# A convolution and patch-FFT network on one core: all passes written out, pairs of steps from the first dw on, inverse and dw alternating

## The chip, the cores and the metric

The kernel runs on one core of a Trainium2 chip. The metric is the device time of one execution in microseconds (us); the number of record is the median of several runs. A profile of one further execution is read for the reasons.

## The reference, cut to what matters

The input x has 16 images of 32 channels and 96 x 96 pixels. Two residual stages follow each other:

```python
x = x + conv9x9(group_norm(x), gaussian_taps(l0_weight)) + l0_bias     # 32 -> 32 channels
h = conv1x1(group_norm(x), w_in, b_in)                                 # 32 -> 64 channels
f = rfft2(h in patches of 8 x 8) * fft1
f = gelu(real and imaginary parts) * fft2
h = irfft2(f)                                                          # back to pixels
h = gelu(depthwise_conv7x7(h, w_dw) + b_dw)                            # 64 channels
x = x + conv1x1(h, w_out, b_out)                                       # 64 -> 32 channels
```

## The kernel before, in words

The program is written out by hand for five engines. Each engine has its own instruction stream, and semaphores join them. It works image by image in passes. Pass `it` does three things at once: the 9 x 9 convolution of image `it` (`conv_part`, line 890), the patch-FFT stage of image `it - 1` (called spectral here), and the last 1 x 1 projection with the store of image `it - 2`. There are 18 passes, 0 to 17; passes 1 to 15 have both convolution and spectral work.

A pass has 40 steps. The convolution has 324 matmuls per image, which `CONV_TO` deals out over the steps as filling between the spectral work. The 64 channels of the spectral stage are 16 groups of four, named m = 0 to 15 here. A group goes through this chain:

- **forward** (TensorE, line 930) makes the spectrum of group m in step 18 + m;
- VectorE scales it (line 738), ScalarE takes the gelu (line 508), GpSimd weighs it (line 431);
- **inverse** (TensorE, line 943) brings group m back to pixels in step 20 + m;
- VectorE copies the even half to z (line 750, `to_z`), ScalarE the odd half (line 494, `odd_to_z`);
- SyncE issues six DMAs for every two groups that copy the borders from z to zside (line 360, the side copies); the 8 relay DMAs of line 326, two quarters of an image that is handed on, stand in the same queue at step 24;
- **dw** (TensorE, line 961), the depthwise convolution as matmuls on z and zside, comes for group m in step 24 + m;
- ScalarE takes the last gelu into pix (line 501, `gelu_pixels`), which frees the bank of PSUM that dw of group m + 2 needs.

ScalarE also rounds the next input of the convolution (x_hi, line 478, `split_high`), in step 33 two of them for the image that follows. These wait for GpSimd's xt (line 415), and GpSimd makes it only after it has weighed group 15.

Visits of TensorE to the spectral work come in two forms. `taken(n, conv)` says which. A single step puts one visit into the middle of its share of the convolution. A pair (an even step n and n + 1) puts one visit behind the whole convolution of step n and does the work of both steps in it. Before, pairs begin at `IDFT_STEP` (20). So "pair 34" means steps 34 and 35, with inverse of groups 14 and 15 and dw of groups 10 and 11.

The functions `one_pass` of SyncE, ScalarE and VectorE run passes 3 to 14 in a hardware loop (`Fori`) of six rounds with two passes each. GpSimd loops over passes 1 to 14. In a loop the values that a wait compares with sit in registers and are worked out by register instructions. TensorE's passes are written out already.

Of the kernel before, what the change touches and what calls it, by code (L numbers as in the profile page):

```python
# [22 lines left out]
B, C, H, W = 16, 32, 96, 96  # L23
# [49 lines left out]
WIN_STEP, DFT_STEP, IDFT_STEP, DW_STEP = 9, 18, 20, 24  # L73
# [11 lines left out]
def finished(n):  # L85

    return range(CONV_TO[n] // MACS, CONV_TO[n + 1] // MACS)


def taken(n, conv):  # L90

    if not conv or n < IDFT_STEP:
        return (n,)
    return () if n % 2 else (n, n + 1)

# [19 lines left out]
def build(nc, x, l0_weight, l0_bias, w_in, b_in, fft1, fft2, dw_taps, b_dw, w_out, b_out,  # L115
          c_dft, c_idft, c_ident, c_group, c_grid, out):
    ctx = ExitStack()
    with ctx:
# [164 lines left out]
        def _(sp):  # L283
# [89 lines left out]
            one_pass(0, 0, 0, True, True, False, False)  # L373
            one_pass(1, 1, 1, True, True, True, False)
            one_pass(2, 0, 1, True, True, True, True)
            with sp.Fori(0, B // 2 - 2) as pair:
                one_pass(2 * pair + 3, 1, pair + 2, True, True, True, True)
                one_pass(2 * pair + 4, 0, pair + 2, True, True, True, True)
            one_pass(B - 1, 1, B // 2, True, False, True, True)
            one_pass(B, 0, B // 2, False, False, True, True)  # L380
            one_pass(B + 1, 1, B // 2, False, False, False, True)
# [3 lines left out]
        def _(pool):  # L385
# [72 lines left out]
                transform(0, a)  # L458
                split_low(0, a)
            one_pass(0, True, True, False)  # L460
            with pool.Fori(1, B - 1) as it:
                one_pass(it, True, True, True)
            one_pass(B - 1, True, False, True)
            one_pass(B, False, False, True)
# [1 line left out]
        @block.scalar  # L466
        def _(act):

            act.wait_ge(setup_dve, 6)
            nc.scalar.activation(small[:, 2, :], small[:, 0, :], ACT.Sin).then_inc(setup_act, 1)  # L470
            nc.scalar.activation(small[:, 3, :], small[:, 1, :], ACT.Sin).then_inc(setup_act, 1)
            act.wait_ge(setup_dve, 29)
            nc.scalar.activation(gauss, gtmp, ACT.Exp, scale=-0.5).then_inc(setup_act, 1)
            def split_high(i, a, first):
                wait_xt(act, i, a)
                if not first:
                    act.wait_ge(conv_done, ACCS * i + a + 1 - PARTS)
                nc.scalar.activation(x_hi[:, a % PARTS, :, PAD9:PAD9 + W], xt[:, a % 2, :, :], ACT.Copy).then_inc(hi_ready, 1)  # L478

            def turned_copy(i, u):  # L480

                act.wait_ge(turn_done, UNITS * i + u + 1)
                if u >= 2:
                    act.wait_ge(out_done, UNITS * i + u - 1)
                nc.scalar.activation(turned[:, u % 2].rearrange("p e m -> p (e m)"), two_ps[u % 2][:, :], ACT.Copy).then_inc(turn_ready, 1)  # L485

            def odd_to_z(last, m):

                if 0 <= m < GROUPS:
                    act.wait_ge(idft_done, GROUPS * last + m + 1)  # L490
                    if m >= ZRING:
                        act.wait_ge(dw_done, GROUPS * last + m - ZRING + 1)
                    for to, pixels in halo_parts(m, 1):
                        nc.scalar.activation(to, pixels, ACT.Copy).then_inc(z_odd, 1)  # L494

            def gelu_pixels(last, m):

                if 0 <= m < GROUPS:
                    act.wait_ge(dw_done, GROUPS * last + m + 1)
                    for a in range(2):  # L500
                        nc.scalar.activation(pix[:, 2 * m + a, :], dw_ps[m % 2][:, NPATCH * a:NPATCH * (a + 1)], ACT.Gelu,  # L501
                                             bias=bdw_col[:, 2 * m + a:2 * m + a + 1]).then_inc(gelu2, 1)

            def gelu_spectrum(last, m):

                if 0 <= m < GROUPS:
                    act.wait_ge(scaled, 2 * GROUPS * last + 2 * (m + 1))
                    nc.scalar.activation(spectrum[0:NFR, m % YRING], spectrum[0:NFR, m % YRING], ACT.Gelu).then_inc(gelu1, 1)  # L508

            def one_pass(it, parity, seen, conv, prep, spectral, output):  # L510
                last = it - 1
                for n in range(STEPS):
                    if output and n < UNITS:
                        turned_copy(it - 2, n)
                    r = n - XBN_STEP
                    if spectral and 0 <= r < BR:

                        if r == 0:
                            act.wait_ge(norm2, it)
                            act.wait_ge(relayed[1 - parity], RELAYS * seen)  # L520
                        nc.scalar.activation(xbn[:, r].rearrange("p c (y x) -> p y c x", y=PATCH),
                                             xb[:, 1 - parity, PATCH * r:PATCH * (r + 1), :].rearrange("p y (c x) -> p y c x", c=PC),
                                             ACT.Identity, bias=gn2[:, 7:8], scale=gn2[:, 6:7]).then_inc(xbn_ready, 1)
                    steps = taken(n, conv) if spectral else ()
                    if len(steps) < 2:
                        for step in steps:
                            odd_to_z(last, step - IDFT_STEP)
                            gelu_pixels(last, step - DW_STEP)
                            gelu_spectrum(last, step - DFT_STEP)
                    for i, a in ahead(it, n, conv, prep):  # L530
                        split_high(i, a, isinstance(i, int) and i == 0 and a < PARTS)
                    if len(steps) == 2:
                        gelu_spectrum(last, n - DFT_STEP)
                        odd_to_z(last, n - IDFT_STEP)
                        odd_to_z(last, n + 1 - IDFT_STEP)
                        gelu_pixels(last, n - DW_STEP)
                        gelu_pixels(last, n + 1 - DW_STEP)
                        gelu_spectrum(last, n + 1 - DFT_STEP)

            act.wait_ge(zeroed, 7)  # L540
            act.wait_ge(gauss_ready, 1)
            for q, b, yo, tap in toep_shares["act"]:
                nc.scalar.activation(toep[q, (2, 0, 3)[b], :, C * yo:C * yo + C], tap_row(q, tap), ACT.Copy).then_inc(toep_copied, 1)
            for j, (source, scale) in enumerate(toep_parts):
                if j < AHEAD - 1:
                    split_high(0, j, True)
                act.wait_ge(combined, min(j + 1, 4))
                if j >= 4:
                    act.wait_ge(toep_copied, len(toep_blocks))
                nc.scalar.activation(taps_hi[:, j], source, ACT.Copy, scale=scale).then_inc(rounded, 1)  # L550
            split_high(0, AHEAD - 1, True)
            act.wait_ge(const_loads, CONSTS)
            for q in range(BANDS):
                nc.scalar.activation(win[C * q:C * q + C, :, q], win_in[C * q:C * q + C, :], ACT.Copy).then_inc(win_laid, 1)
            one_pass(0, 0, 0, True, True, False, False)
            one_pass(1, 1, 1, True, True, True, False)
            one_pass(2, 0, 1, True, True, True, True)
            with act.Fori(0, B // 2 - 2) as pair:
                one_pass(2 * pair + 3, 1, pair + 2, True, True, True, True)
                one_pass(2 * pair + 4, 0, pair + 2, True, True, True, True)  # L560
            one_pass(B - 1, 1, B // 2, True, False, True, True)
            one_pass(B, 0, B // 2, False, False, True, True)
            one_pass(B + 1, 1, B // 2, False, False, False, True)

        @block.vector
        def _(dve):
# [185 lines left out]
            def one_pass(it, parity, seen, conv, prep, spectral, output):  # L752
                last = it - 1
                if spectral:
                    group_mean(gn2, st2, bn2, BN_N * it, mean2)
                for n in range(STEPS):
# [14 lines left out]
                    steps = taken(n, conv) if spectral else ()  # L771
# [10 lines left out]
                    if prep and n == STATS_STEP + 8:  # L782
                        group_norm(gn1, it + 1, rstd1, norm1)
                        dve.wait_ge(norm1, it + 2)
                    for a in (finished(n - 1) if conv and 0 < n <= IDFT_STEP else ()):
                        add_product(it, parity, a, 1)
                    for i, a in ahead(it, n, conv, prep):
                        if a % PARTS >= POOL_PARTS:
# [2 lines left out]
                        lean(i, s)  # L791
                    for a in (finished(n) if conv else ()):
                        add_product(it, parity, a, 0)
                        if n >= IDFT_STEP:
                            add_product(it, parity, a, 1)
                    for i, s in new_chunks(it, n, conv, prep):
                        normalise(i, parity if i is it else 1 - parity, s)
# [57 lines left out]
            one_pass(0, 0, 0, True, True, False, False)  # L855
            one_pass(1, 1, 1, True, True, True, False)
            one_pass(2, 0, 1, True, True, True, True)
            with dve.Fori(0, B // 2 - 2) as pair:
                one_pass(2 * pair + 3, 1, pair + 2, True, True, True, True)
                one_pass(2 * pair + 4, 0, pair + 2, True, True, True, True)  # L860
            one_pass(B - 1, 1, B // 2, True, False, True, True)
            one_pass(B, 0, B // 2, False, False, True, True)
            one_pass(B + 1, 1, B // 2, False, False, False, True)
# [2 lines left out]
        def _(pe):  # L866
# [99 lines left out]
            def one_pass(it, first, conv, prep, spectral, output):  # L966
                last = it - 1
                for n in range(STEPS):
# [24 lines left out]
                        forward(last, n)  # L993
                    for step in steps:
                        inverse(last, step)
                    for step in steps:
                        depthwise(last, step)
                    if len(steps) == 2:
                        forward(last, n + 1)
# [103 lines left out]
```

## Time and profile before

| what | value |
|---|---|
| runs | 3, median 1796.45 us (1791.68 to 1802.48) |
| the profiled execution | 1796.12 us, of which 1793.9 us span |
| TensorE matmul busy | 1674.5 us, 93% of the span |
| TensorE weight load busy | 1448.4 us, 81% |
| VectorE, ScalarE, GpSimd busy | 66%, 47%, 35% |
| granted TensorE clock, mean | 0.989 of 2.4 GHz |

The sum of the prediction is made against the profiled execution, 1796.12 us. Matmuls overlap, so the busy share of TensorE says little; the starts of its instructions in the timeline say where it stood still. Times of the timeline count from the start of the span.

### The profile page before, as it was taken

To read this page: it belongs to the slowest core of one execution; us is meant where nothing else is said; L and a number is where in the kernel's file an instruction comes from. 1 tells how busy PE (TensorE), PEld (TensorE's weight loads), DVE (VectorE), ACT (ScalarE), POOL (GpSimd) and SP (SyncE) were. 2 spreads that over 40 slices of the span, in tenths; PEclk is the share of its full clock that TensorE was granted. 3 is DMA by queue.
4 is the path that set the end of the run, shared out by engine and by line. 5 is a ranking of instruction groups with operands and counts; after the bars stand their busy time and mean duration, and the time that the engine had idled before them with its cause. 6 is when DMAs were issued, how large, how long until landed. Compare 5 with 4: busy or idle time off the path is not lost.

```text
span 1793.9 us, 39590 instructions
## 1 busy us (share of the span) xinstructions
PE 1674.5 (93%) x14208; PEld 1448.4 (81%) x14208; DVE 1185.2 (66%) x2826; ACT 850.8 (47%) x1963; POOL 622.8 (35%) x683
## 2 busy tenths in 40 slices
PE   0789999999999999999999999999999999999996
PEld 0778888889788888978888888888978888888855
DVE  7758486684857658485775848668485765848472
ACT  3216435363544626445362653536354462645564
POOL 4234243242433424243341424324243342424121
PEclk9899999999999999999999999999999999999989
DMA  7222322334232333422333232233423233322222
GB/s 133 36 44 68 73 67 61 68 87 80 61 71 60 77 67 79 84 59 60 65 79 78 68 73 65 63 69 86 80 62 72 61 74 67 79 55 64 57 72 68
DMA packets 219802, 125.28 MB, mean 70 GB/s; under 512 B 118744, under 2 KB 217432, under 8 KB 217432
## 3 DMA queue, kind: packets, MB, share of 16 engines
q1 hardware_dynamic: 219608, 122.76, 31.5%
q8 instruction: 114, 1.87, 0.5%
q14 instruction: 80, 0.66, 0.1%
HBM read 23.59 MB, written 18.87 MB: 24 GB/s over the span
## 4 chain that ended last, share of the span: by engine, by line
PE 31%; issue 29%; POOL 19%; DVE 11%; ACT 4%; SPq 2%; DMA 2%; POOLq 1%; DVEq 0%; ACTq 0%
PE conv_ps L890 12%; POOL yg L431 11%; PE inv_ps L913 6%; PE dw_ps L961 4%; POOL x_lo L424 3%; PE two_ps L903 3%; DVE patches L768 3%; DVE st L583 2%; SPq L360 2%; ACT z L494 2%; PE two_ps L988 2%; POOL xt L415 2%; DMA zside<-z 2%; PE two_ps L930 1%; PE inv_ps L988 1%
## 5 line engine op out<-in xcount | busy, mean ns | idle before, releaser
L890 PE MATMUL conv_ps<-x_hi,taps_lo 128*128 128x288 f32 x1728 | 566.2, 328 | 0.0
L890 PE MATMUL conv_ps<-x_hi,taps_hi 128*128 128x288 f32 x1728 | 529.7, 307 | 21.9 <-DVE taps_lo L833 14.9
L890 PE MATMUL conv_ps<-x_lo,taps_hi 128*128 128x288 f32 x1728 | 530.0, 307 | 0.0
L431 POOL TENSOR_TENSOR yg<-yg,fft_col 80x576 f32<-80x576 f32 x256 | 293.0, 1145 | 487.1 <-ACT yg L508 487.1
L750 DVE COPY z<-inv_ps 64x288 f32<-64x288 f32 (+2 forms) x768 | 332.3, 433 | 58.1 <-PE inv_ps L943 38.2
L890 PEld LDWEIGHTS conv_ps<-x_hi,taps_hi 128*128 128x128 f32 x1728 | 328.5, 190 | 43.9 <-issue 22.9
L890 PEld LDWEIGHTS conv_ps<-x_lo,taps_hi 128*128 128x128 f32 x1728 | 328.5, 190 | 32.2 <-issue 31.4
L890 PEld LDWEIGHTS conv_ps<-x_hi,taps_lo 128*128 128x128 f32 x1728 | 328.3, 190 | 24.8 <-issue 19.1
L508 ACT ACTIVATE yg<-yg 80x576 f32<-80x576 f32 x256 | 175.2, 684 | 298.5 <-DVE yg L738 298.4
L494 ACT ACTIVATE z<-inv_ps 64x288 f32<-64x288 f32 (+2 forms) x768 | 302.6, 394 | 23.9 <-PE inv_ps L943 5.0
L424 POOL TENSOR_TENSOR x_lo<-xt,x_hi 128x288 fp32r<-128x288 f32 x192 | 154.1, 803 | 372.1 <-ACT x_hi L478 372.1
L738 DVE TENSOR_TENSOR yg<-two_ps,fft_col 80x288 f32<-80x288 f32 x512 | 209.2, 448 | 93.8 <-PE two_ps L930 91.0
L478 ACT ACTIVATE x_hi<-xt 128x288 fp32r<-128x288 f32 x192 | 84.7, 442 | 381.6 <-POOL xt L415 263.6
L961 PE MATMUL dw_ps<-z,dw 128*64 128x144 f32 x2048 | 218.5, 289 | 18.0 <-DMA zside<-z 9.3
L961 PE MATMUL dw_ps<-zside,dw 96*64 96x144 f32 x2048 | 216.8, 287 | 0.0
L930 PE MATMUL two_ps<-patches,dft 64*80 64x288 f32 x1024 | 186.9, 442 | 23.8 <-DVE patches L768 22.0
L501 ACT ACTIVATE pix<-dw_ps,bdw_col 128x144 f32<-128x144 f32 x512 | 157.3, 381 | 65.2 <-PE dw_ps L961 62.6
L943 PEld LDWEIGHTS inv_ps<-yg,idft 80*64 80x64 f32 x2048 | 118.6, 138 | 73.3 <-issue 37.3
L943 PE MATMUL inv_ps<-yg,idft 80*64 80x144 f32 x2048 | 165.5, 298 | 7.7 <-POOL yg L431 7.4
L809 DVE SCALAR_TENSOR_TENSOR xb<-inv_ps,bout_col,xb 128x256 f32<-128x256 f32 x144 | 69.7, 484 | 138.9 <-PE inv_ps L913 137.1
L961 PEld LDWEIGHTS dw_ps<-z,dw 128*64 128x64 f32 x2048 | 136.8, 137 | 26.4 <-DMA zside<-z 13.4
L913 PE MATMUL inv_ps<-yg,wout 128*128 128x256 f32 x576 | 149.7, 383 | 3.5 <-ACT yg L485 3.5
(109 smaller groups left out, 1736.8 us busy)
## 6 DMA issues: line engine op xcount, KB each, us to landing
zside<-z SPq DMA_DIRECT2D x768, 78.0 KB, 2.8
x<-in_x_dram SPq DMA_DIRECT2D x64, 288.0 KB, 5.9
xb<-x SPq DMA_DIRECT2D x256, 72.0 KB, 2.1
out_dram<-xb SPq DMA_DIRECT2D x64, 288.0 KB, 4.0
dw<-in_dw_taps_dram SPq DMA_DIRECT2D x4, 1024.0 KB, 15.0
wout<-in_w_out_dram SPq DMA_DIRECT2D x8, 4.0 KB, 2.0
zside<-in_c_grid_dram SPq DMA_DIRECT2D x1, 121.5 KB, 2.1
xb<-in_l_weight_dram SPq DMA_DIRECT2D x4, 12.0 KB, 1.7
```

What stands on the lines that cost most here:

```text
L424: pool.tensor_tensor(x_lo[:, a % PARTS, :, PAD9:PAD9 + W], xt[:, a % 2, :, :], x_hi[:, a % PARTS, :, PAD9:PAD9 + W].bitcast(F32), ALU.subt ...
L431: pool.tensor_tensor(spectrum[0:NFR, m % YRING], spectrum[0:NFR, m % YRING], fft2_col[0:NFR, GC * m:GC * (m + 1)].unsqueeze(2).broadcast_t ...
L494: nc.scalar.activation(to, pixels, ACT.Copy).then_inc(z_odd, 1)
L501: nc.scalar.activation(pix[:, 2 * m + a, :], dw_ps[m % 2][:, NPATCH * a:NPATCH * (a + 1)], ACT.Gelu, bias=bdw_col[:, 2 * m + a:2 * m + a + ...
L508: nc.scalar.activation(spectrum[0:NFR, m % YRING], spectrum[0:NFR, m % YRING], ACT.Gelu).then_inc(gelu1, 1)
L738: v.tensor_tensor(spectrum[0:NFR, m % YRING].rearrange("f c (n p) -> f p c n", p=2)[:, p], two_ps[p][0:NFR, 0:GC * NPOS].rearrange("f (c n ...
L750: v.tensor_copy(to, pixels).then_inc(z_even, 1)
L890: done = mm(conv_ps[a % CONV_BANKS][:, 0:CN], taps[:, j, dx, :], data[:, j, :, dx:dx + W], start=(i == 0), stop=(i == MACS - 1))
L913: done = mm(inv_ps[u % 2][:, 0:UQ * PX], wout[:, c].rearrange("p q o -> p (q o)"), turned[:, u % 2, :, PX * c:PX * (c + 1)].rearrange("p e ...
L930: done = mm(two_ps[p][0:NFR, 0:GC * NPOS], dft[PX * p:PX * (p + 1), 0:NFR], data, start=True, stop=True)
L943: done = mm(inv_ps[m % 2][PX * c:PX * (c + 1), NPATCH * a:NPATCH * (a + 1)], idft[0:NFR, :], spectrum[0:NFR, m % YRING, 2 * a + c, :], sta ...
L961: done = mm(dw_ps[m % 2][PX * c:PX * (c + 1), NPATCH * a:NPATCH * (a + 1)], dw[0:rows, ch, side, :], data.rearrange("p (r c) -> p r c", c= ...
```

## The change

It has three parts. The loops of SyncE, GpSimd, ScalarE and VectorE are written out, so that their waits compare with constants and no branch is left. Pairs begin at step 24 (`DW_STEP`), where the first dw stands, so steps 20 to 23 become four single steps; VectorE then also puts off the second half of an `add_product` by a step up to step 24 instead of 20. Inside a pair TensorE does inverse, dw, inverse, dw in place of inverse, inverse, dw, dw, and ScalarE follows with its copies and gelus in the same order.

```diff
 def taken(n, conv):
-    if not conv or n < IDFT_STEP:
+    if not conv or n < DW_STEP:
         return (n,)
     return () if n % 2 else (n, n + 1)
...
 # SyncE, ScalarE and VectorE
-            with sp.Fori(0, B // 2 - 2) as pair:
-                one_pass(2 * pair + 3, 1, pair + 2, True, True, True, True)
-                one_pass(2 * pair + 4, 0, pair + 2, True, True, True, True)
+            for it in range(3, B - 1):
+                one_pass(it, it % 2, (it + 1) // 2, True, True, True, True)
...
 # GpSimd
-            with pool.Fori(1, B - 1) as it:
+            for it in range(1, B - 1):
                 one_pass(it, True, True, True)
...
 # ScalarE
                     if len(steps) == 2:
                         gelu_spectrum(last, n - DFT_STEP)
-                        odd_to_z(last, n - IDFT_STEP)
-                        odd_to_z(last, n + 1 - IDFT_STEP)
-                        gelu_pixels(last, n - DW_STEP)
-                        gelu_pixels(last, n + 1 - DW_STEP)
+                        for step in steps:
+                            odd_to_z(last, step - IDFT_STEP)
+                            gelu_pixels(last, step - DW_STEP)
                         gelu_spectrum(last, n + 1 - DFT_STEP)
...
 # VectorE
-                    for a in (finished(n - 1) if conv and 0 < n <= IDFT_STEP else ()):
+                    for a in (finished(n - 1) if conv and 0 < n <= DW_STEP else ()):
                         add_product(it, parity, a, 1)
...
-                        if n >= IDFT_STEP:
+                        if n >= DW_STEP:
                             add_product(it, parity, a, 1)
...
 # TensorE
                     for step in steps:
                         inverse(last, step)
-                    for step in steps:
                         depthwise(last, step)
```

TensorE at step 20 of a pass: two_ps is the spectrum of the forward, inv_ps the pixels of the inverse, conv_ps the convolution. Before, the visit of pair 20:

```order
L890 MATMUL conv_ps0<-x_hi,taps_hi 128x288
L930 MATMUL two_ps0<-patches,dft 80x288
L930 MATMUL two_ps1<-patches,dft 80x288
L943 MATMUL inv_ps0<-yg,idft 64x144 x4
L943 MATMUL inv_ps1<-yg,idft 64x144 x4
L930 MATMUL two_ps0<-patches,dft 80x288
L930 MATMUL two_ps1<-patches,dft 80x288
L890 MATMUL conv_ps0<-x_lo,taps_hi 128x288
```

and now, the single visit of step 20:

```order
L886 MATMUL conv_ps1<-x_hi,taps_lo 128x288
L926 MATMUL two_ps0<-patches,dft 80x288
L926 MATMUL two_ps1<-patches,dft 80x288
L939 MATMUL inv_ps0<-yg,idft 64x144 x4
L886 MATMUL conv_ps0<-x_hi,taps_hi 128x288
```

The second forward and the second inverse have moved behind 13 matmuls of the convolution, to a visit of their own in step 21.

TensorE in pair 24, where dw_ps is the output of dw. Before:

```order
L943 MATMUL inv_ps0<-yg,idft 64x144 x4
L943 MATMUL inv_ps1<-yg,idft 64x144 x4
L961 MATMUL dw_ps0<-z,dw 64x144 x2
L961 MATMUL dw_ps0<-zside,dw 64x144 x2
L961 MATMUL dw_ps0<-z,dw 64x144 x2
L961 MATMUL dw_ps0<-zside,dw 64x144 x2
L961 MATMUL dw_ps1<-z,dw 64x144 x2
```

and now:

```order
L939 MATMUL inv_ps0<-yg,idft 64x144 x4
L957 MATMUL dw_ps0<-z,dw 64x144 x2
L957 MATMUL dw_ps0<-zside,dw 64x144 x2
L957 MATMUL dw_ps0<-z,dw 64x144 x2
L957 MATMUL dw_ps0<-zside,dw 64x144 x2
L939 MATMUL inv_ps1<-yg,idft 64x144 x4
L957 MATMUL dw_ps1<-z,dw 64x144 x2
```

The inverse of the odd group has moved behind the dw of the even one.

ScalarE in pair 34, where the copies to z of groups 14 and 15 and the gelus into pix of groups 10 and 11 stand. Before:

```order
L478 ACTIVATE x_hi<-xt 128x3x96
L490 REGISTER_ALU
L494 ACTIVATE z<-inv_ps0 64x2x12x12
L494 ACTIVATE z<-inv_ps0 24x2x11x12
L494 ACTIVATE z<-inv_ps0 32x2x11x12
L490 REGISTER_ALU
L494 ACTIVATE z<-inv_ps1 64x2x12x12
L494 ACTIVATE z<-inv_ps1 24x2x11x12
L494 ACTIVATE z<-inv_ps1 32x2x11x12
L501 ACTIVATE pix<-dw_ps0,bdw_col 128x144 x2
L501 ACTIVATE pix<-dw_ps1,bdw_col 128x144 x2
```

and now:

```order
L477 ACTIVATE x_hi<-xt 128x3x96 x2
L493 ACTIVATE z<-inv_ps0 64x2x12x12
L493 ACTIVATE z<-inv_ps0 24x2x11x12
L493 ACTIVATE z<-inv_ps0 32x2x11x12
L500 ACTIVATE pix<-dw_ps0,bdw_col 128x144 x2
L493 ACTIVATE z<-inv_ps1 64x2x12x12
L493 ACTIVATE z<-inv_ps1 24x2x11x12
L493 ACTIVATE z<-inv_ps1 32x2x11x12
L500 ACTIVATE pix<-dw_ps1,bdw_col 128x144 x2
```

The gelu of group 10 has moved ahead of the copy of group 15, and the register instructions are gone.

## Rows read from the trace of the kernel before

**Rows 1.** Waits: engine, line, waited for: us in total, times, longest us.
```profile
PEld inv_ps L943 <- POOL yg L431: 34.6, 72, 0.8
...
PE dw_ps L961 <- DMA zside<-z: 9.3, 11, 3.0
```

**Rows 2.** Timeline of PE, pair 20, pass 6: start us, us, engine, line, operation.
```profile
671.17 0.30 PE L890 MATMUL conv_ps<-x_hi,taps_lo 128*128 128x288 f32 x1
671.31 0.30 PE L890 MATMUL conv_ps<-x_hi,taps_hi 128*128 128x288 f32 x1
671.54 0.72 PE L930 MATMUL two_ps<-patches,dft 64*80 64x288 f32 x4
672.18 1.20 PE L943 MATMUL inv_ps<-yg,idft 80*64 80x144 f32 x16
673.31 0.72 PE L930 MATMUL two_ps<-patches,dft 64*80 64x288 f32 x4
673.96 0.41 PE L890 MATMUL conv_ps<-x_lo,taps_hi 128*128 128x288 f32 x1
674.20 0.30 PE L890 MATMUL conv_ps<-x_hi,taps_lo 128*128 128x288 f32 x1
```

**Rows 3.** Timeline of PE, pass 6: pair 24 (684), pair 32 (713).
```profile
684.22 1.44 PE L943 MATMUL inv_ps<-yg,idft 80*64 80x144 f32 x16
685.49 0.42 PE L961 MATMUL dw_ps<-z,dw 128*64 128x144 f32 x4
...
713.67 1.20 PE L943 MATMUL inv_ps<-yg,idft 80*64 80x144 f32 x16
714.70 0.42 PE L961 MATMUL dw_ps<-z,dw 128*64 128x144 f32 x4
...
715.69 0.42 PE L961 MATMUL dw_ps<-z,dw 128*64 128x144 f32 x4
...
716.78 0.71 PE L930 MATMUL two_ps<-patches,dft 64*80 64x288 f32 x4
```

**Rows 4.** Timeline of PE, ACT and SP's queue (SPq), pairs 34 to 38, pass 6.
```profile
721.65 0.71 PE L943 MATMUL inv_ps<-yg,idft 80*64 80x144 f32 x8 [0.45 <-POOL yg L431]
...
725.12 2.49 ACT L494 ACTIVATE z<-inv_ps 64x288 f32<-64x288 f32 x6
727.64 1.20 ACT L501 ACTIVATE pix<-dw_ps,bdw_col 128x144 f32<-128x144 f32 x4
...
727.68 3.79 SPq L360 DMA_DIRECT2D zside<-z  x6
...
728.43 0.47 PE L961 MATMUL dw_ps<-z,dw 128*64 128x144 f32 x4 [0.63 <-ACT pix L501]
...
733.87 0.47 PE L961 MATMUL dw_ps<-z,dw 128*64 128x144 f32 x4
```

**Rows 5.** DMA issues by kind: count, KB each, median us from issue to landing.
```profile
zside<-z SPq DMA_DIRECT2D x768, 78.0 KB, 2.8
```

**Rows 6.** Timeline of PE and ACT, pass 2, not in ScalarE's loop: forward 15, copies of pair 34.
```profile
290.92 0.72 PE L930 MATMUL two_ps<-patches,dft 64*80 64x288 f32 x4
...
299.02 2.50 ACT L494 ACTIVATE z<-inv_ps 64x288 f32<-64x288 f32 x6
```

**Rows 7.** Timeline of SP's queue and PE, relays and side copies before dw 4, pass 6.
```profile
687.64 5.16 SPq L326 DMA_DIRECT2D xb<-x  x8
692.97 4.06 SPq L360 DMA_DIRECT2D zside<-z  x6
...
700.20 0.42 PE L961 MATMUL dw_ps<-z,dw 128*64 128x144 f32 x4
```

**Rows 8.** Timeline, VectorE after a loop's branch (529), PE, VectorE without a branch (633).
```profile
529.01 0.06 DVE L576 MEMSET gn<- 128x1 f32 x1 [1.66 <-issue]
...
530.04 0.28 PE L870 MATMUL dw_ps<-gn,group 128*128 128x1 f32 x2
...
633.75 0.31 DVE L577 BATCH_NORM_AGGREGATE gn<-st 128x2 f32<-128x36 f32 x1
```

More of the change, by code:

```diff
@@ L557, in _ @@
             one_pass(2, 0, 1, True, True, True, True)
-            with act.Fori(0, B // 2 - 2) as pair:
-                one_pass(2 * pair + 3, 1, pair + 2, True, True, True, True)
-                one_pass(2 * pair + 4, 0, pair + 2, True, True, True, True)
+            for it in range(3, B - 1):
+                one_pass(it, it % 2, (it + 1) // 2, True, True, True, True)
             one_pass(B - 1, 1, B // 2, True, False, True, True)
@@ L857, in _ @@
             one_pass(2, 0, 1, True, True, True, True)
-            with dve.Fori(0, B // 2 - 2) as pair:
-                one_pass(2 * pair + 3, 1, pair + 2, True, True, True, True)
-                one_pass(2 * pair + 4, 0, pair + 2, True, True, True, True)
+            for it in range(3, B - 1):
+                one_pass(it, it % 2, (it + 1) // 2, True, True, True, True)
             one_pass(B - 1, 1, B // 2, True, False, True, True)
```

## The prediction

> **What bounds the kernel now.** I read the waits first, then the timeline of TensorE through one middle pass (pass 6, from 636 to 743 us), then the timelines of the engines that it waited for. The waits say that TensorE's stream sets the pace and seldom stops for the spectral chain. Loading the weights of an inverse waited 34.6 us in all for GpSimd's weigh, at most 0.8 us at a time, and dw waited 9.3 us for the side copies [rows 1]. The timeline says where in a pass this falls. In pair 24 the inverses of groups 4 and 5 take 1.27 us to the first dw (684.22 to 685.49), in pair 32 the same work takes 1.03 us (713.67 to 714.70) [rows 3]: the 0.24 us are a wait for the weigh of group 5. In pair 34 the inverse of group 15 waits 0.45 us, and dw of group 12 waits 0.63 us for ScalarE's gelu of group 10 [rows 4]. The last dangerous place is dw of group 14 (dw 14 below). It waits for nothing in pass 6, but only just. ScalarE ends the copies of groups 14 and 15 at 727.61 (725.12 and 2.49), SyncE begins to issue the six side copies at 727.68 and is done at 731.47 [rows 4]. An issue takes 3.79/6 = 0.63 us, so the last one begins at about 730.8; 2.8 us later [rows 5], at about 733.6, it has landed, and dw 14 begins at 733.87 [rows 4].
>
> **The single steps 20 to 23.** They make four visits out of two, so there are two more ways in and out of the convolution. In the convolution a matmul starts 0.14 us after the one before; the step from it to a forward is 0.23 us (671.31 to 671.54), and the first one after a visit takes 0.24 us (673.96 to 674.20) [rows 2]. So a further visit costs 0.09 + 0.10 us. The inverses of two groups take 1.13 us up to the forward behind them (672.18 to 673.31) [rows 2]. How long 8 matmuls take up to a convolution no row shows; the way out to the forward ends in the same kind of change, so I add 0.05 for the second one. That is 0.24 us a pair, **0.48 us a pass**; ends 0.3 and 0.6. The forwards themselves cost the same in both forms. Nothing in these steps waits for TensorE's partners so far, and a single step leaves them more time. VectorE now has a copy to z, which waits for an inverse in mid step, ahead of the `add_product` that frees a bank of the convolution. The next block for that bank starts a whole block of 27 matmuls later, 27 x 0.14 = 3.8 us, and six copies and two additions fit in there: nothing.
>
> **The alternation, pair 24 to 32.** The inverse of group 5 comes a whole dw later, 0.99 us (714.70 to 715.69) [rows 3]. That covers its wait: **-0.24 us a pass**. Before, a pair costs 1.03 and 2.08 us (713.67 to 716.78) [rows 3]. The new one has one change more, from dw back to an inverse. The trace does not show it without a wait. The half of dw that another dw follows takes 0.99 us, the half that a forward follows takes 1.09 us [rows 3], so the change costs 0 to 0.10 us, over five pairs 0 to 0.5 us a pass. I take 0: the opposite change, inverse to dw, is inside the 1.03 us for 16 matmuls, which leaves nothing for a gap.
>
> **dw 4.** Its side copies stand in SyncE's queue behind eight relays, which begin when the side copies of groups 2 and 3 are out. They are issued from 692.97 to 697.03, so they land at about 696.4 + 2.8 = 699.2, and dw 4 begins at 700.20 [rows 5, 7]: 1.0 us to spare. Now the copy of group 3 ends later. By rows of pair 20, the inverse of the odd group ends at 671.54 + 1.77 before; as a single it starts with 7 convolution matmuls fewer ahead and 13 more behind the first visit, which by the intervals above makes it 1.7 us later, and from that a copy of three instructions in place of six, half of 2.49 us, takes back 1.2 us [rows 4]. So the queue moves by about 0.5 us, and dw 4 itself comes 0.5 us earlier in its pair. The slack is then used up, 0 us in this pass and less where a DMA is slow: **+0.1 us a pass**, ends 0 and 0.6.
>
> **Pair 34 to dw 14.** With dw 10 ahead of it, the inverse of group 15 no longer waits, and the gelu of group 10 now stands ahead of the copy of group 15, so dw 12 no longer waits either: TensorE would come to dw 14 by 0.45 + 0.63 = 1.08 us earlier, at 732.8. But the same move puts two gelus, half of 1.20 us [rows 4], in front of the copy that the side copies wait for. What the loops do here can be read from pass 2, where ScalarE is written out already: the copies begin 8.10 us after the forward of group 15 (290.92 to 299.02) [rows 6], in pass 6 it is 8.34 us (716.78 to 725.12) [rows 3, 4]. So writing out gives 0.24 us and the gelus take 0.60 us: the side copies land 0.36 us later, at about 734.0. TensorE waits there 1.2 us and gives back all that it gained. Against 733.87 that is **+0.2 us a pass**; ends -0.2 (copies that land early) and +0.7 (the whole 0.60, with a slow DMA more often). Everything after dw 14 keeps the shift.
>
> **Writing out the loops** costs or gives nothing else that I can find on the path. After a branch VectorE stood still for 1.66 us (529.01), but the TensorE matmul that needs its result runs at 530.04 without a wait [rows 8].
>
> **The sum.** 0.48 - 0.24 + 0 + 0.1 + 0.2 = 0.54 us for each of passes 1 to 14, 7.5 us; pass 15 has no next image to round in step 33, so its copies come early, and I count it at nothing. From the profiled execution, 1796.12 us: **1803 us**. That execution lies 0.3 us under the median of the runs, which changes nothing. About 0.5%, 9 us, is what a measurement of this kernel can tell from no change; the forecast is inside it.
>
> **The rivals.**
> - *The freed waits stay freed.* If the side copies of groups 14 and 15 are not the limit, because the chain without register instructions is shorter still, dw 14 starts when TensorE comes: 0.48 - 0.24 - 0.45 - 0.63 = -0.84 us over 15 passes, 1784 us. For it: GpSimd is written out as well, and no row shows that. Against it: 1.2 us would have to go from a chain of busy instructions.
> - *The branches are on the path.* The stall is 1.66 us behind a branch and none without one (633.75) [rows 8]. If every one of VectorE's six branches reached TensorE, removing them would give 10 us: 1793 us. Against it: the matmul at 530.04 did not wait. By the Trainium skill, "Runtime: NRT & Kernel Launch", Instruction fetch mechanics, a taken branch to a target outside the fetched window has to fetch it before execution goes on; the trace agrees with such a stall on VectorE (1.66 us) and shows it hidden here.
> - *The side copies become the bound (slower).* SyncE's queue, fed later at both places, holds up dw 4 by 0.6 and dw 14 by 0.7 us in every pass: 0.24 + 1.3 = 1.54 us, over 14 passes 22 us, 1818 us. It decides once the copies of group 15 land later than 17.1 us after the forward of group 15 starts (716.78 to 733.87) [rows 3, 4]. For it: the slack is small. Against it: TensorE's own delay of 0.24 us eats into the lateness at dw 4.
> - *The change back costs (slower).* If dw to inverse takes the 0.10 us of the way out to a forward, 0.5 us a pass come on top: 1.04 us, 1811 us. For it: all other changes of operands in these rows cost some 0.1 us. Against it: inverse to dw does not.
>
> That the change does not do what it says is excluded by the order of the instructions.
>
> **How the numbers follow.** Forecast 0.55, freed waits 0.08, branches 0.08, side copies 0.17, change back 0.12. Faster by over 0.5% (under 1787): only the freed waits, 0.08. Slower by over 0.5% (above 1805): the last two and 0.03 from the upper end of the forecast, 0.32. Within: 0.60. The range 1793 to 1817 us takes in the forecast with its ends, the branches, the change back and half of the side copies.
>
> **What would show it.** Right: no wait at the inverses of groups 5 and 15 and at dw 12; a wait of about 1.2 us for the side copies at dw 14 in nearly every pass, so that this wait grows from 9.3 to some 17 us or more; four visits with steps of 0.23 and 0.24 us at steps 20 to 23; 1.03 + 2.08 us for a pair, now split. Wrong: dw 14 without a wait while passes get shorter (first rival), passes shorter by the same amount only where a branch was (second), waits at dw 4 (third), or a dw of 1.09 us ahead of an inverse (fourth).

## The result, and the profile after

The changed kernel takes 1809.13 us (median of 7 runs, 1808.12 to 1815.26), the kernel before 1796.45 us beside it (7 runs). The ratio is 1.0072, with a 95% interval of 1.0050 to 1.0095. It is slower by 12.7 us; 7 us were forecast, and the time lies inside the range. It does not lie within 0.5% of the time before, which was held likeliest, but above.

The profiled execution of the changed kernel has a span of 1805.8 us, against 1793.9 before. The waits of its page that answer to [rows 1] (engine, line, waited for: us in total, times, longest us):

```profile
PEld inv_ps L939 <- POOL yg L430: 13.9, 27, 1.0
...
PE dw_ps L957 <- DMA zside<-z: 19.9, 18, 2.9
```

Waiting for weigh has fallen from 34.6 to 13.9 us, waiting for the side copies has grown from 9.3 to 19.9 us, in 18 waits instead of 11. To place the loss in a pass, I took the starts of four matmuls in each of the 13 passes 2 to 14 and averaged the distances (forward m is the first matmul of the forward of group m):

| us, mean of passes 2 to 14 | before | after | difference | forecast |
|---|---|---|---|---|
| forward 0 to forward 6 (steps 18 to 23) | 19.09 | 19.81 | +0.72 | +0.48 |
| forward 6 to forward 15 | 33.19 | 33.00 | -0.19 | -0.24 + 0.1 |
| forward 15 to dw 14 | 17.29 | 17.69 | +0.40 | +0.2 |
| dw 14 to the next forward 0 | 36.80 | 36.76 | -0.04 | 0 |
| whole pass | 106.37 | 107.25 | +0.88 | +0.54 |

Thirteen times 0.88 is 11.4 of the 11.9 us by which the spans differ.

**The single steps.** TensorE at step 20 of pass 6, to be read beside [rows 2] (start us, us, engine, line, operation):

```profile
673.44 0.30 PE L886 MATMUL conv_ps<-x_lo,taps_hi 128*128 128x288 f32 x1
673.57 0.29 PE L886 MATMUL conv_ps<-x_hi,taps_lo 128*128 128x288 f32 x1
673.79 0.71 PE L926 MATMUL two_ps<-patches,dft 64*80 64x288 f32 x4
674.44 0.71 PE L939 MATMUL inv_ps<-yg,idft 80*64 80x144 f32 x8
675.08 0.40 PE L886 MATMUL conv_ps<-x_hi,taps_hi 128*128 128x288 f32 x1
675.32 0.29 PE L886 MATMUL conv_ps<-x_lo,taps_hi 128*128 128x288 f32 x1
```

The step in takes 0.22 us and the first convolution matmul behind the visit 0.24 us, as read before. The new thing is the way from eight inverses straight back to the convolution: 674.44 to 675.08, 0.64 us. Two of them make 1.28 us, where the sixteen inverses of a pair took 1.13 us up to the forward behind them.

**The alternation.** TensorE in pair 26 of pass 6 (the three further starts of each dw are left out):

```profile
695.54 0.71 PE L939 MATMUL inv_ps<-yg,idft 80*64 80x144 f32 x8
696.08 0.42 PE L957 MATMUL dw_ps<-z,dw 128*64 128x144 f32 x4
...
697.07 0.66 PE L939 MATMUL inv_ps<-yg,idft 80*64 80x144 f32 x8
697.56 0.42 PE L957 MATMUL dw_ps<-z,dw 128*64 128x144 f32 x4
...
698.65 0.47 PE L926 MATMUL two_ps<-patches,dft 64*80 64x288 f32 x2
```

A dw ahead of an inverse takes 0.99 us (696.08 to 697.07), the same as a dw ahead of a dw in [rows 3]. The pair takes 3.11 us (695.54 to 698.65), again as in [rows 3] (713.67 to 716.78). The change back costs nothing.

**Pair 34 to dw 14.** Two passes are worth reading. In pass 11 the DMAs ran undisturbed, as they did in pass 6 of before (TensorE, ScalarE and SyncE's queue, SPq):

```profile
1258.31 0.47 PE L926 MATMUL two_ps<-patches,dft 64*80 64x288 f32 x2
...
1266.55 1.23 ACT L493 ACTIVATE z<-inv_ps 64x288 f32<-64x288 f32 x3
1267.81 0.65 ACT L500 ACTIVATE pix<-dw_ps,bdw_col 128x144 f32<-128x144 f32 x2
1268.48 1.23 ACT L493 ACTIVATE z<-inv_ps 64x288 f32<-64x288 f32 x3
...
1269.78 3.78 SPq L360 DMA_DIRECT2D zside<-z  x6
...
1270.53 0.47 PE L957 MATMUL dw_ps<-z,dw 128*64 128x144 f32 x4 [0.72 <-ACT pix L500]
...
1275.58 0.47 PE L957 MATMUL dw_ps<-z,dw 128*64 128x144 f32 x4 [0.54 <-DMA zside<-z]
```

The two gelus stand between the two sets of copies from 1267.81 to 1268.48, 0.67 us. The copies end at 1269.71 (1268.48 and 1.23), 11.40 us after forward 15; in [rows 3, 4] it was 10.83 us (716.78 to 727.61). dw 14 begins 17.27 us after forward 15, and 17.09 us before. So an undisturbed pass lost 0.18 us here. A wait that had not been there is dw 13's, 0.72 us for the gelu of group 11; it lies inside the time that dw 14 would wait anyway.

In pass 6 the copies end at the same distance, but the side copies land late (forward 15 stands at 720.45 here):

```profile
730.62 1.23 ACT L493 ACTIVATE z<-inv_ps 64x288 f32<-64x288 f32 x3
...
731.91 3.78 SPq L360 DMA_DIRECT2D zside<-z  x6
...
738.87 0.47 PE L957 MATMUL dw_ps<-z,dw 128*64 128x144 f32 x4 [1.69 <-DMA zside<-z]
```

Here dw 14 comes 18.42 us after forward 15. Such passes exist in both kernels. By the landings recorded in the traces, the time from the end of the copy of group 15 to the last landing is 5.81 to 5.86 us in an undisturbed pass and up to 7.0 us in others, with a mean over the 13 passes of 6.22 us before and 6.25 us after. What differs is the room. Before, dw 14 came 0.40 to 0.45 us after the landing in the seven undisturbed passes and 0.04 us after it in the other six. After, it is 0.04 or 0.05 us in all thirteen, so every late landing now shows in full.

### The profile page after: what moved, and what is told of

It is laid out like the page before. It is cut to its first block, busy times and chain, and to the rows that moved or that the text cites. A ratio compares the mean times of both kernels' runs of the same rounds, so it can differ in the third digit from the quotient of the medians.

```text
span 1805.8 us, 37456 instructions
## 1 busy us (share of the span) xinstructions
PE 1680.4 (93%) x14208; PEld 1447.8 (80%) x14208; DVE 1190.6 (66%) x2826; ACT 861.3 (48%) x1963; POOL 625.5 (35%) x683
## 3 DMA queue, kind: packets, MB, share of 16 engines
q8 instruction: 114, 1.87, 0.5%
## 4 chain that ended last, share of the span: by engine, by line
PE 74%; DVE 12%; SPq 4%; DMA 3%; issue 3%; ACT 3%; POOL 0%; POOLq 0%; ACTq 0%; DVEq 0%
PE conv_ps L886 32%; PE dw_ps L957 12%; PE two_ps L926 9%; PE inv_ps L939 8%; PE inv_ps L909 6%; SPq L360 3%; DVE patches L765 3%; PE two_ps L899 3%; DMA zside<-z 3%; DVE st L580 2%; PE two_ps L984 2%; ACT z L493 1%; DVE x L713 1%; PE inv_ps L984 1%; DVE x L708 1%
## 5 line engine op out<-in xcount | busy, mean ns | idle before, releaser
L957 PE MATMUL dw_ps<-z,dw 128*64 128x144 f32 x2048 | 218.9, 290 | 30.1 <-DMA zside<-z 19.9
L500 ACT ACTIVATE pix<-dw_ps,bdw_col 128x144 f32<-128x144 f32 x512 | 166.8, 377 | 75.9 <-PE dw_ps L957 71.1
L939 PE MATMUL inv_ps<-yg,idft 80*64 80x144 f32 x2048 | 181.5, 299 | 1.3 <-POOL yg L430 1.0
L957 PEld LDWEIGHTS dw_ps<-z,dw 128*64 128x64 f32 x2048 | 135.7, 138 | 41.5 <-DMA zside<-z 25.2
```

The costliest lines, as they stand in the source:

```text
L939: done = mm(inv_ps[m % 2][PX * c:PX * (c + 1), NPATCH * a:NPATCH * (a + 1)], idft[0:NFR, :], spectrum[0:NFR, m % YRING, 2 * a + c, :], sta ...
L957: done = mm(dw_ps[m % 2][PX * c:PX * (c + 1), NPATCH * a:NPATCH * (a + 1)], dw[0:rows, ch, side, :], data.rearrange("p (r c) -> p r c", c= ...
```

## The experiments

My theory after the result: the loss has two places, the single steps (0.72 us a pass) and dw 14 (0.40 us). At dw 14 the freed waits of TensorE bring nothing, because the side copies bound it, and they are late through the gelu that the alternation puts between ScalarE's copies. Rivals: TensorE's own new order costs time; the written-out loops cost time; the side copies are late through SyncE's queue and not through ScalarE. The first four kernels take the change apart; each was timed beside the kernel before (1796.94 us, 25 runs).

**e1_loops**: the kernel before, with the loops of four engines written out and nothing else.

```diff
-            with act.Fori(0, B // 2 - 2) as pair:
-                one_pass(2 * pair + 3, 1, pair + 2, True, True, True, True)
-                one_pass(2 * pair + 4, 0, pair + 2, True, True, True, True)
+            for it in range(3, B - 1):
+                one_pass(it, it % 2, (it + 1) // 2, True, True, True, True)
```

> The kernel before with the loops of SyncE, GpSimd, ScalarE and VectorE written out and nothing else. Theory (the branches are hidden behind slack): the stall of 1.66 us behind VectorE's branch goes from the trace, the passes keep their 106.5 us, the time is that of before within 3 us (1793 to 1799). Rival (the branches are on the path): about 10 us less, 1786.

Measured: 1792.2 us, ratio 0.9970 (0.9959 to 0.9981). The loops alone gain 4.7 us. The pass becomes 0.39 us shorter, 0.28 of it between forward 15 and dw 14 (17.29 to 17.01). Where a branch stood, VectorE now goes on without a gap:

```profile
526.56 1.48 DVE L726 BATCH_NORM_STATS2 st<-x 128x6 f32<-128x384 f32 x3
528.09 0.31 DVE L575 BATCH_NORM_AGGREGATE gn<-st 128x2 f32<-128x36 f32 x1
```

That is not what pays: the stage with the branch, dw 14 to the next forward 0, gains 0.04 us. In pass 6 forward 15 starts at 717.06 in this kernel, and the copies, dw 12 and dw 14 read:

```profile
725.13 2.50 ACT L493 ACTIVATE z<-inv_ps 64x288 f32<-64x288 f32 x6
...
728.45 0.47 PE L958 MATMUL dw_ps<-z,dw 128*64 128x144 f32 x4 [0.47 <-ACT pix L500]
...
733.88 0.47 PE L958 MATMUL dw_ps<-z,dw 128*64 128x144 f32 x4
```

The copies begin 8.07 us after forward 15 instead of 8.34, and everything behind them follows. Which of the four written-out loops gives this was not taken apart.

**e2_singles**: the kernel before, with single steps up to step 24 and nothing else.

```diff
-    if not conv or n < IDFT_STEP:
+    if not conv or n < DW_STEP:
...
-                    for a in (finished(n - 1) if conv and 0 < n <= IDFT_STEP else ()):
+                    for a in (finished(n - 1) if conv and 0 < n <= DW_STEP else ()):
...
-                        if n >= IDFT_STEP:
+                        if n >= DW_STEP:
```

> The kernel before with single steps 20 to 23 (and VectorE's half additions put off up to step 24) and nothing else. Theory from the trace of the change (a single visit's way from an inverse back to the convolution is dearer than I had it): 0.7 us for each of 15 passes, 10 us more, 1806. What the prediction had: 0.48 us, 7 us more, 1803. Rival (these steps are free and all of the loss is at dw 14): no change.

Measured: 1820.85 us, ratio 1.0137 (1.0121 to 1.0153). That is 24 us and not the loss of the single steps alone. Forward 0 to forward 6 grows by 0.71 us as in the change (0.72), but forward 6 to forward 15 grows by 0.83 us too (33.19 to 34.02). Pair 24 of pass 6 shows it:

```profile
692.64 0.71 PE L943 MATMUL inv_ps<-yg,idft 80*64 80x144 f32 x8
694.28 0.71 PE L943 MATMUL inv_ps<-yg,idft 80*64 80x144 f32 x8 [0.92 <-POOL yg L431]
694.82 0.42 PE L961 MATMUL dw_ps<-z,dw 128*64 128x144 f32 x4
```

and GpSimd ahead of it:

```profile
692.32 0.80 POOL L424 TENSOR_TENSOR x_lo<-xt,x_hi 128x288 fp32r<-128x288 f32 x1 [2.75 <-ACT x_hi L478]
693.08 1.14 POOL L431 TENSOR_TENSOR yg<-yg,fft_col 80x576 f32<-80x576 f32 x1
```

The inverse of group 5 waits 0.92 us for its weigh. In pass 6 the weigh ends 5.88 us after the forward of group 5, before 5.27 us; and the inverse of group 4 follows that forward after 4.30 us, before after 4.60 us. The weigh is later because of GpSimd's own order. In a pair it weighs groups 4 and 5 one after the other and then makes the x_lo of step 23; in single steps that x_lo, which waits for ScalarE's x_hi, stands ahead of the weigh of group 5. The weigh starts when the x_lo is done (692.32 and 0.80), though the gelu of group 5 had ended at 691.69. Single steps make this wait, and the alternation hides it: in the changed kernel the same stage takes 33.00 us. It hides it only just. With the alternation and no single steps (e8 below) the inverse of group 5 starts 0.86 us after its weigh ends in that pass, with both 0.05 us, which is the distance that it also has where it waits.

**e3_alt**: the kernel before, with only the alternation on TensorE and ScalarE.

```diff
-                        odd_to_z(last, n - IDFT_STEP)
-                        odd_to_z(last, n + 1 - IDFT_STEP)
-                        gelu_pixels(last, n - DW_STEP)
-                        gelu_pixels(last, n + 1 - DW_STEP)
+                        for step in steps:
+                            odd_to_z(last, step - IDFT_STEP)
+                            gelu_pixels(last, step - DW_STEP)
...
                         inverse(last, step)
-                    for step in steps:
                         depthwise(last, step)
```

> The kernel before with inverse, dw, inverse, dw inside a pair on TensorE and ScalarE's copies and gelus in that order, and nothing else. Theory (dw 14 waits for the side copies, and the gelu of group 10 ahead of the copy of group 15 makes them late): 0.2 us less at pair 24 and 0.4 us more at dw 14 in each pass, 1 to 5 us more in all (1797 to 1801), and a wait of over 1 us for zside at dw 14 in every middle pass. Rival (the waits that it frees at the inverse of group 15 and at dw 12 stay freed): 18 us less, 1778.

Measured: 1802.14 us, ratio 1.0025 (1.0015 to 1.0034). The alternation gains 0.20 us between forward 6 and forward 15 (33.19 to 32.99) and loses 0.69 us up to dw 14 (17.29 to 17.98). dw 13 now waits 0.72 us for its gelu and dw 14 1.00 us for its side copies (means); before, dw 13 did not wait and dw 14 waited 0.17 us. So the 1.08 us that TensorE gained stand there again, and the waits for the side copies (9.3 us in [rows 1]) have become:

```profile
PE dw_ps L960 <- DMA zside<-z: 22.3, 21, 3.4
```

**e4_act_old**: the change, with ScalarE's four calls in their old order, so that no gelu stands between the copies.

```diff
-                        for step in steps:
-                            odd_to_z(last, step - IDFT_STEP)
-                            gelu_pixels(last, step - DW_STEP)
+                        odd_to_z(last, n - IDFT_STEP)
+                        odd_to_z(last, n + 1 - IDFT_STEP)
+                        gelu_pixels(last, n - DW_STEP)
+                        gelu_pixels(last, n + 1 - DW_STEP)
```

> The changed kernel with ScalarE's old order in a pair (both copies to z, then the gelus), TensorE still alternating. Theory: the copy of group 15 ends 0.5 us earlier, dw 12 waits about 0.7 us for the gelu of group 10 again, dw 14 starts 0.3 to 0.5 us earlier after the forward of group 15: 4 to 7 us under the changed kernel, 1802 to 1805. Rival (ScalarE's order does not matter, TensorE's own order makes the loss): 1809 as the changed kernel.

Measured: 1799.66 us, ratio 1.0018 (1.0007 to 1.0029), 9.5 us under the change. TensorE keeps its new order here, so its order is not what costs. The copies of group 15 end 10.57 us after forward 15 (mean; the change 11.39), and forward 15 to dw 14 takes 17.01 us (the change 17.69). In exchange dw of pair 34 waits longer for its gelu, without harm to dw 14:

```profile
PE dw_ps L958 <- ACT pix L500: 14.4, 14, 1.0
...
PE dw_ps L958 <- DMA zside<-z: 8.3, 11, 2.9
```

That left the question what holds ScalarE's copies back for 8 us behind forward 15. The x_hi of the next image stand ahead of them, in step 33, and wait for GpSimd's xt. In pass 6 of before:

```profile
722.46 0.44 ACT L478 ACTIVATE x_hi<-xt 128x288 fp32r<-128x288 f32 x1 [2.09 <-POOL xt L415]
724.65 0.44 ACT L478 ACTIVATE x_hi<-xt 128x288 fp32r<-128x288 f32 x1 [1.74 <-POOL xt L415]
725.12 2.49 ACT L494 ACTIVATE z<-inv_ps 64x288 f32<-64x288 f32 x6
```

The next kernels put these two x_hi, with the xt and x_lo that belong to them, to step 35, behind the copies of pair 34, in the changed kernel, in the kernel before and in a mixture of both. The last one of this set is the change without single steps. The kernel before takes 1796.42 us here (15 runs).

**e5_after_late** and **e6_before_late**: the change, and the kernel before, with this line added.

```diff
+SPLIT[7] = SPLIT[8] = 35
```

> The changed kernel with the two x_hi of the next image's first blocks (and the GpSimd work ahead of them) put off from step 33 to step 35, so that ScalarE copies groups 14 and 15 to z right after their inverses. Theory (the side copies behind dw 14 are late because ScalarE stands at GpSimd's xt before it copies): the copies end about 3 us earlier, the waits at dw 14 (1.2 us and more a pass) vanish, 1.5 us less for each of 14 passes, 21 us under the changed kernel, 1788. Rival (dw 14 is held by SyncE's issue and slow DMAs, whenever the copies end): less than 5 us. Risk: the first blocks of the next image come too late and the next pass begins with a wait.

> The kernel before with the same two x_hi put off from step 33 to step 35. Theory: the wait of 0.63 us at dw 12 and what there is at dw 14 (0.2 us in the mean) vanish, the wait of the inverse of group 15 stays: 0.8 us for each of 14 passes, 11 us less, 1785. Rival (late first blocks): no gain or a loss.

Measured: 1783.58 us (0.9935, 0.9921 to 0.9948) and 1783.45 us (0.9928, 0.9915 to 0.9942). The line gives the change 25.5 us and the kernel before 13 us, and with it the two take the same time. In e5, pass 6, forward 15 starts at 710.17:

```profile
714.63 1.23 ACT L495 ACTIVATE z<-inv_ps 64x288 f32<-64x288 f32 x3 [0.82 <-PE inv_ps L941]
...
725.92 0.47 PE L959 MATMUL dw_ps<-z,dw 128*64 128x144 f32 x4
```

ScalarE is now early and waits 0.82 us for the inverse: the copies begin 4.46 us after forward 15 and not 8.24, and dw 14 comes without a wait, 15.75 us after forward 15 (mean 15.75 too, in place of 17.69). On average it starts 1.87 us after its side copies have landed. Thirteen times 1.94 is 25.2 us, nearly the whole gain of 25.5. In e6 the stage takes 16.41 us, 0.66 more than in e5: dw 12 and dw 14 no longer wait there either, but the inverse of group 15 still waits for its weigh (0.45 us), and the alternation takes that wait away. So with the side copies out of the way the alternation keeps what it frees, and with its 0.19 us ahead of forward 15 that pays for the single steps.

**e7_mix_late**: the loops written out, the alternation, pairs from step 20 on as before, and the line above. **e8_no_singles**: the same without the line, which is the change without its single steps. Both take the three lines of e2 back.

```diff
-    if not conv or n < DW_STEP:
+    if not conv or n < IDFT_STEP:
```

> Loops written out, pairs from step 20 as before, inverse and dw alternating, and the two x_hi in step 35. Theory: 0.2 us at pair 24, 0.6 us at the inverse of group 15, 0.6 us at dw 12 and 0.2 us at dw 14 are saved in each of 14 passes, 1.6 us, 22 us less than before, 1774; faster than both kernels. Rival (alternating costs something on its own): no faster than the kernel before with the x_hi put off, 1785.

> The changed kernel with pairs from step 20 as before, that is loops written out and inverse and dw alternating. Theory: the single steps' 0.7 us a pass are gone, 10 us under the changed kernel, 1799. What the prediction had for them: 7 us, 1802. Rival (the loss is all at dw 14): 1808.

Measured: e8 1798.52 us, 1.0014 (1.0004 to 1.0025), which is 10.6 us under the change: the single steps cost that. e7 1771.83 us, **0.9866 (0.9847 to 0.9885)**, the fastest of all and 24.6 us under the kernel before. Its waits for the side copies are fewer than before, and of the inverses' only 13.6 us are left:

```profile
PEld inv_ps L941 <- POOL yg L432: 13.6, 28, 0.9
...
PE dw_ps L959 <- DMA zside<-z: 7.6, 7, 3.5
```

All stage times together, in us per pass (mean of passes 2 to 14), with the end of the copy of group 15 after forward 15:

| kernel | forward 0 to 6 | forward 6 to 15 | forward 15 to dw 14 | dw 14 to forward 0 | copy 15 ends |
|---|---|---|---|---|---|
| before | 19.09 | 33.19 | 17.29 | 36.80 | 10.81 |
| e1_loops | 19.10 | 33.12 | 17.01 | 36.76 | 10.57 |
| e2_singles | 19.80 | 34.02 | 17.32 | 36.80 | 10.80 |
| e3_alt | 19.10 | 32.99 | 17.98 | 36.80 | 11.63 |
| e8_no_singles | 19.10 | 32.99 | 17.79 | 36.76 | 11.39 |
| after | 19.81 | 33.00 | 17.69 | 36.76 | 11.39 |
| e4_act_old | 19.80 | 33.00 | 17.01 | 36.76 | 10.57 |
| e6_before_late | 19.09 | 33.18 | 16.41 | 36.79 | 6.94 |
| e5_after_late | 19.80 | 32.99 | 15.75 | 36.75 | 7.61 |
| e7_mix_late | 19.10 | 33.03 | 15.75 | 36.76 | 7.62 |

The rivals fall by these. TensorE's new order costs nothing (e4). The loops gain (e1). SyncE's queue passes on what ScalarE's copies give it: as long as dw 14 stands at its landing or within 0.4 us of it, the stage from forward 15 to dw 14 moves with the last column by nearly the same amount, from 10.57 and 17.01 to 11.63 and 17.98.

## Why the prediction was right or wrong, point by point

The direction and the two main places were right, the size was not: 0.54 us a pass were forecast and 0.88 came. So the time came out 0.72% slower, and the class held likeliest, within 0.5%, missed. Two terms of the sum were too small, dw 4 was too large. (The sum itself is 1796.12 + 7.5 = 1803.6 us, given as 1803.)

- **The single steps**, forecast +0.48, measured +0.72 (e2, and the change against e8). The way in and the first matmul behind a visit cost what was read. The step that failed is "I add 0.05 for the second one": the second way from the inverses to the convolution adds 1.28 - 1.13 = 0.15 us. With it a pair costs 0.09 + 0.10 + 0.15 = 0.34 us, two of them 0.68; the last 0.04 us of the 0.72 are not placed. I had put the upper end at 0.6, so the bound was too narrow as well; the way out was taken from the step to a forward, which is a different one.
- **"Nothing in these steps waits for TensorE's partners so far, and a single step leaves them more time"** holds inside steps 20 to 23, where no inverse waits in e2 or in the change, but not for group 5, whose forward stands in step 23 and whose inverse comes in pair 24. e2 shows 0.92 us of new wait there, since the x_lo of step 23 now stands ahead of its weigh. The prediction did not look at GpSimd's order. It costs the change nothing only because the alternation gives that inverse a dw's time, and the two come together in the same diff.
- **The alternation**, forecast -0.24, measured -0.19 to -0.20 (after, e3). Its own reason holds: a dw in front covers the wait of group 5. **The change from dw back to an inverse** costs 0, as forecast, and so the rival that prices it at 0.10 us falls.
- **dw 4**, forecast +0.1 with all slack gone. The slack fell from 1.29 to 0.68 us (means), and dw 4 stood still for 0.5 us in one pass of 13, 0.04 us a pass. This term was too large.
- **Pair 34 to dw 14**, forecast +0.2, measured +0.40. That TensorE would give back the 1.08 us that it gains, and that the side copies are what it waits for, was right; e3, e4 and e5 show it. An undisturbed pass lost 0.18 us, near the 0.2, but out of two errors that cancel: the copies of group 15 end 0.57 us later and not 0.36, and dw 14 had 0.40 us of room before and not 0.27 (the landing was reckoned from a median, 733.6, and came at 733.47; dw 14 stands at 733.87). The copies are later since two gelus cost 0.67 us where they stand apart, not half of the 1.20 us of four in a row, and since of the 0.27 us that writing out gains only 0.10 is left there: the copies begin 8.24 us after forward 15, in e1 8.07. The other 0.22 us the prediction had named only as an end of its range, "a slow DMA more often". The landings were hardly later on the mean (6.25 against 6.22 us behind the copy); but the 0.4 us that took up a part of each late one were gone. The step that failed is that one pass, pass 6, was taken for the mean of thirteen. The wait that was to show it, about 1.2 us at dw 14, came as 0.96 us in the mean, because 0.72 us already stand at dw 13, which the prediction did not name.
- **Writing out the loops**, forecast at nothing but the 0.24 us at pair 34. Alone it gives 4.7 us, of which the 0.28 us at dw 14 times 13 are 3.6. So the read-off from pass 2 was right, and what else it gives is about 1 us. The rival that had the branches on the path (10 us) is not borne out: the gap of 1.66 us behind the branch closed, and the gain came at another place. The Trainium skill, "Runtime: NRT & Kernel Launch", Instruction fetch mechanics, says that a taken branch whose target lies outside the fetched window must fetch it before execution goes on. The gap, which is gone with the branch, agrees with that; no run shows that a fetch filled it.
- **The rivals.** The side copies did become the bound, but at dw 14 alone: by the prediction's own point (17.1 us after forward 15) they land at 17.20 us or later in every pass. Its price of 22 us counted on dw 4 too, which did not happen. That the freed waits stay freed was refuted for this change, and is what happens in e5, where the x_hi are out of the way.

## What to carry to other kernels

A wait that an engine loses is only worth something if what it waits for next is early: find the next due time, and the work ahead of its supplier, before the wait is priced. Here one line that moves the supplier's other work (the x_hi on ScalarE) gave 13 us where the whole change lost 12.7. With it the alternation and the written-out loops turned from a loss of 2 us (e8) into a gain of 11.6 us (e7 against e6); the single steps stayed a loss. Where a landing has little room, price it over all passes and not in one: a transfer whose time scatters costs its excess over the room, so that taking the last 0.4 us of room away cost as much again as the shift itself.

## What the runs showed of the hardware that was not expected

- ScalarE's gelus from PSUM overlap where they follow each other: one takes 0.38 us (732.74 in pass 6 of the changed kernel), two in a row 0.65 us, four in a row 1.20 us [rows 4], so that breaking four into two and two costs some 0.1 us.
- An issue of a side copy in SyncE's queue takes 0.60 us as a rule, but single ones took up to 1.9 us; the five passes of before whose landing at dw 14 was latest (6.5 to 7.0 us) each have one of 1.3 to 1.8 us among the six. In the changed kernel's pass 6 the issues took their usual 3.78 us and the landing was late by itself, by 1.1 us. Of the 1136 issues of all kinds in SyncE's queue after the first 100 us of before, 66 took over 0.7 us. 47 of these lie within 0.2 us of a fetch of instructions (114 fetches of 16 KB in a queue of their own), of the 1070 shorter ones 56. That is a coincidence in time; no run took the fetches away, so the cause stays open.
- In every kernel the first forward of a pass still waits for VectorE's patches (21.9 us in 15 waits in e7, 1.5 us each). Nothing here was tried against it.
